# First routing of a mixture-of-experts and Mamba kernel: setup, logits, choice and norms rearranged

## The diff under test

- Setup issues only the gate, the first quarter of X and the gate's bias, and waits for none of them; the routing issues the other quarters and b1 and waits where each is used.
- TensorE makes 36 products whose output is not used, ahead of the first transpose; the logits' products read the gate 16 times over, so that 128 columns are streamed instead of 8, of which 8 are copied out.
- The choice is made for tiles 0 to 15 and then for tiles 16 to 31.
- The normalised rows have a buffer for all 8 groups; groups 5, 6 and 7 are normalised by ScalarE, the others by VectorE, and SyncE stores them in order ahead of the weights and the copy of X to sums.

```diff
         QUARTERS, HALVES = 4, 2
         Q = TT // QUARTERS
+        ON_ACT = (5, 6, 7)
+        WARM = 36
+        CHOSEN = [slice(0, TT // 2), slice(TT // 2, TT)]
...
-            def store(h):
-                for g in range(NX):
-                    sp.wait_ge(xn_ok, h * NX + (g + 1))
-                    sp.dma_start(xrows[bass.ds(h * (NX * 4 * P) + g * 4 * P, 4 * P), 0:D].rearrange("(t p) d -> p t d", p=P),
-                                 xn[:, g, :, :]).then_inc(xn_out[g], 16)
-
             if x_dram is None:
                 sp.wait_ge(xn_ok, 1)
-                sp.dma_start(xrows[TOKENS - CT:TOKENS, 0:D].rearrange("(t p) d -> p t d", p=P), xn[:, 0, :, :]).then_inc(xn_out[0], 16)
+                sp.dma_start(xrows[TOKENS - CT:TOKENS, 0:D].rearrange("(t p) d -> p t d", p=P), xn[:, 0, :, :]).then_inc(xn_out, 16)
             else:
-                for h in range(HALVES):
-                    for q in (2 * h, 2 * h + 1):
-                        sp.wait_ge(x_in[q], 16)
-                        sp.sem_inc(x_ready, 1)
-                    if h > 0:
-                        for g in range(NX):
-                            sp.wait_ge(xn_out[g], h * 16)
-                            sp.sem_inc(xn_free, 1)
-                    store(h)
-                for g in range(NX):
-                    sp.wait_ge(xn_out[g], HALVES * 16)
+                for q in range(1, QUARTERS):
+                    load_rows(sp, nc, C, X, x_dram, q)
+                sp.dma_start(C["b1"][:, :], b1).then_inc(setup_sem("b1_in"), 16)
+                for g in range(NG):
+                    if g in ON_ACT:
+                        sp.wait_ge(xn_late, ON_ACT.index(g) + 1)
+                    else:
+                        sp.wait_ge(xn_ok, g + 1)
+                    sp.dma_start(xrows[g * CT:(g + 1) * CT, 0:D].rearrange("(t p) d -> p t d", p=P), xn[:, g, :, :]).then_inc(xn_out, 16)
...
             for q in range(QUARTERS):
+                if x_dram is not None:
+                    sp.wait_ge(x_in[q], 16)
                 sp.dma_start(sums[q * Q * P:(q + 1) * Q * P, :].rearrange("(t p) d -> p t d", p=P),
...
-            def norm(h, quarter):
-                dve.wait_ge(rstd_ok, h * 2 + (quarter + 1))
-                for g in (2 * quarter, 2 * quarter + 1):
-                    dve.wait_ge(xn_free, h * NX + (g + 1))
-                    for a in range(4):
-                        last = normed(xn[:, g, a, :], h * (2 * Q) + (g * 4 + a))
-                    last.then_inc(xn_ok, 1)
-
-
-            bc = lambda a: a.unsqueeze(2).to_broadcast([P, TT, EXPERTS])
+            def norm(g):
+                dve.wait_ge(rstd_ok, g // 2 + 1)
+                for a in range(CTT):
+                    last = normed(xn[:, g, a, :], g * CTT + a)
+                last.then_inc(xn_ok, 1)
+
+            def chosen(n):
+
+                ts = CHOSEN[n]
+                bc = lambda a: a.unsqueeze(2).to_broadcast([P, TT // 2, EXPERTS])
+                dve.wait_ge(lg_ok, (n + 1) * NX + LG0)
+                dve.wait_ge(rstd_ok, 2 * n + 2)
+                link(V.tensor_tensor(lg[:, ts, :], lg[:, ts, :], bc(rstd[:, ts]), ALU.mult))
+                link(V.tensor_tensor(lg[:, ts, :], lg[:, ts, :], C["gb"][:, :].unsqueeze(1).to_broadcast([P, TT // 2, EXPERTS]), ALU.add))
+                choose(V, dve, link, C, dict(lg=lg, pr=pr, w1=w1, red=red), ts, sh_ok, ex_ok, n + 1)
+
             if x_dram is not None:
-                for h in range(HALVES):
-                    statistics(h * 2)
-                    statistics(h * 2 + 1)
-                    norm(h, 0)
-                    norm(h, 1)
-                dve.wait_ge(lg_ok, TT // 4 + LG0)
-                dve.wait_ge(rstd_ok, QUARTERS)
-                link(V.tensor_tensor(lg[:, :, :], lg[:, :, :], bc(rstd), ALU.mult))
-                link(V.tensor_tensor(lg[:, :, :], lg[:, :, :], C["gb"][:, :].unsqueeze(1).to_broadcast([P, TT, EXPERTS]), ALU.add))
-                choose(V, dve, link, C, dict(lg=lg, pr=pr, w1=w1, red=red), slice(0, TT), sh_ok, ex_ok, 1)
+                statistics(0)
+                statistics(1)
+                norm(0)
+                norm(1)
+                statistics(2)
+                norm(2)
+                norm(3)
+                statistics(3)
+                dve.wait_ge(gb_in, 16)
+                chosen(0)
+                norm(4)
+                chosen(1)
...
+                if q >= 2:
+                    qs = bass.ds(q * Q, Q)
+                    gp.wait_ge(rstd_ok, q + 1)
+                    G.tensor_tensor(shift[:, qs], nmean[:, qs], rs, ALU.mult).then_inc(shift_ok, 1)
...
-                for h in range(HALVES):
-                    for pair in range(0, NX, 2):
-                        for g in range(2):
-                            act.wait_ge(tp_ok, h * NX + (pair + g + 1 + TP0))
-                            nc.scalar.activation(xnT[:, g, :, :], PS[:, 2 * g:2 * g + 2, :], ACT.Copy).then_inc(xnT_ok, 1)
-                        for g in range(2):
-                            act.wait_ge(lgp_ok, h * NX + (pair + g + 1))
-                            nc.scalar.activation(lg[:, bass.ds(h * (NX * 4) + (pair + g) * 4, 4), :],
-                                                 PS[:, 4 + g, 0:4 * EXPERTS].rearrange("p (t e) -> p t e", e=EXPERTS),
-                                                 ACT.Copy).then_inc(lg_ok, 1)
-                act.wait_ge(sh_ok, 1)
-                nc.scalar.activation(lg[:, :, :], lg[:, :, :], ACT.Exp).then_inc(ex_ok, 1)
+                def exponentials(n):
+                    act.wait_ge(sh_ok, n + 1)
+                    nc.scalar.activation(lg[:, CHOSEN[n], :], lg[:, CHOSEN[n], :], ACT.Exp).then_inc(ex_ok, 1)
+
+                def norm(g):
+                    act.wait_ge(shift_ok, g // 2 - 1)
+                    for a in range(CTT):
+                        t = g * CTT + a
+                        last = nc.scalar.activation(xn[:, g, a, :], X[:, t, :], ACT.Identity, scale=rstd[:, t:t + 1], bias=shift[:, t:t + 1])
+                    last.then_inc(xn_late, 1)
+
+                for q in range(QUARTERS):
+                    for g in range(2):
+                        act.wait_ge(tp_ok, 2 * q + (g + 1 + TP0))
+                        nc.scalar.activation(xnT[:, g, :, :], PS[:, 2 * g:2 * g + 2, :], ACT.Copy).then_inc(xnT_ok, 1)
+                    for g in range(2):
+                        act.wait_ge(lgp_ok, 2 * q + (g + 1))
+                        nc.scalar.activation(lg[:, bass.ds((2 * q + g) * CTT, CTT), :],
+                                             PS[:, 4 + g, :].rearrange("p (t w) -> p t w", w=P)[:, :, 0:EXPERTS],
+                                             ACT.Copy).then_inc(lg_ok, 1)
+                    if q == 2:
+                        exponentials(0)
+                        norm(5)
+                exponentials(1)
+                norm(6)
+                norm(7)
...
+                pe.wait_ge(gate_in, 16)
                 pe.wait_ge(mean_set, 1)
                 for k in range(DK):
                     last = nc.tensor.matmul(PS[:, 6, 0:EXPERTS], ones[:, :], C["gate"][:, k, :], start=(k == 0), stop=(k == DK - 1))
                 last.then_inc(mean_ok, 1)
+                for _ in range(WARM):
+                    nc.tensor.matmul(PS[:, 7, 0:P], C["onesb"][:, :], C["upper"][:, :], start=True, stop=True)
...
-                                last = nc.tensor.matmul(PS[:, 4 + g, a * EXPERTS:(a + 1) * EXPERTS],
-                                                        xnT[:, g, k, a * P:(a + 1) * P], C["gate"][:, k, :],
+                                last = nc.tensor.matmul(PS[:, 4 + g, a * P:(a + 1) * P].rearrange("p (n e) -> p n e", e=EXPERTS),
+                                                        xnT[:, g, k, a * P:(a + 1) * P],
+                                                        C["gate"][:, k, :].unsqueeze(1).to_broadcast([P, P // EXPERTS, EXPERTS]),
                                                         start=(k == 0), stop=(k == DK - 1))
...
             rows(0, 1)
+            dve.wait_ge(sem_maker(nc, C, "s")("b1_in"), 16)
...
+def load_rows(sp, nc, C, X, x, q):
+
+    rows = TOKENS // 4
+    sp.dma_start(X[:, q * (TT // 4):(q + 1) * (TT // 4), :],
+                 x[q * rows:(q + 1) * rows, :].rearrange("(t p) d -> p t d", p=P)).then_inc(sem_maker(nc, C, "r0")(f"x_in{q}"), 16)
...
-            sp.dma_start(C["gate"][:, :, :], gate).then_inc(loaded, 16)
-            sp.dma_start(C["gb"][:, :], gate_b.to_broadcast([P, EXPERTS])).then_inc(loaded, 16)
-            sp.dma_start(C["b1"][:, :], b1).then_inc(loaded, 16)
-            for q in range(4):
-                rows = TOKENS // 4
-                sp.dma_start(X[:, q * (TT // 4):(q + 1) * (TT // 4), :],
-                             x[q * rows:(q + 1) * rows, :].rearrange("(t p) d -> p t d", p=P)).then_inc(sem_maker(nc, C, "r0")(f"x_in{q}"), 16)
-            sp.wait_ge(loaded, 48)
+            sp.dma_start(C["gate"][:, :, :], gate).then_inc(gate_in, 16)
```

(44 more changed lines are left out.)

## What the kernel has to compute

```python
def _L0_ffn_ref(h, gate_w, gate_b, W1, b1, W2, b2):
    ...
    x = h.reshape(Tt, Dm)
    logits = x @ gate_w.T + gate_b
    probs = jax.nn.softmax(logits, axis=-1)
    topk_prob, topk_idx = jax.lax.top_k(probs, K)
    y = jnp.zeros((Tt, Dm), dtype=h.dtype)
    for c in range(K):
        ...
        pos = jnp.take_along_axis(jnp.cumsum(oh, axis=0) - 1, idx[:, None], axis=1)[:, 0]
        keep = pos < CAP
        buf_idx = jnp.where(keep, idx * CAP + pos, n_slots)
        xbuf = jnp.zeros((n_slots, Dm), x.dtype).at[buf_idx].set(x, mode='drop')
        xb = xbuf.reshape(E, CAP, Dm)
        hmid = jax.nn.relu(jnp.einsum('ecd,edf->ecf', xb, W1) + b1[:, None, :])
        yb = jnp.einsum('ecf,efd->ecd', hmid, W2) + b2[:, None, :]
        ytok = yb.reshape(n_slots, Dm)[jnp.clip(buf_idx, 0, n_slots - 1)]
        y = y + ytok * (prb * keep.astype(prb.dtype))[:, None]
    return y.reshape(Bb, Ll, Dm)
...
x = x + 0.5 * _L0_ffn_ref(_layernorm(x, axis=-1), ...)
x = x + _L0_attn_ref(_layernorm(x, axis=-1), ...)
x = x + 0.5 * _L0_ffn_ref(_layernorm(x, axis=-1), ...)
```

## Baseline

| what | value |
| --- | --- |
| time, median of 3 runs | 1935.03 us (1923.74 to 1940.07) |
| the profiled execution, time | 1939.23 us |
| the profiled execution, span | 1937.4 us |
| TensorE matmul busy | 1675.3 us (86%) |
| VectorE busy | 1595.2 us (82%) |
| POOL (GpSimd) busy | 1345.4 us (69%) |
| ScalarE busy | 1003.5 us (52%) |
| DMA issues of X, 4 x 1024 KB | median 9.5 us from issue to landing |

### One profiled run, no edit

The page is one execution under the profiler, slowest core; times in us unless marked ns, Lnnn a source line. Parts: engine busy times, 40 slices in busy tenths (PEclk is TensorE's granted clock), DMA queues, the critical chain, the costliest instruction groups (busy, mean ns, idle before and its releaser), DMA issues. The chain is left out here.

```text
span 1937.4 us, 31442 instructions
## 1 busy us (share of the span) xinstructions
PE 1675.3 (86%) x10922; PEld 1397.6 (72%) x10924; DVE 1595.2 (82%) x2685; ACT 1003.5 (52%) x1703; POOL 1345.4 (69%) x845
## 2 busy tenths in 40 slices
PE   8399999996578689998989999898796699999996
PEld 8399999996245556656566665656774699999996
DVE  5677768666689999999999999999996677777764
ACT  2333333332376778687687778777652433333331
POOL 1157556547299899898989999898962366555555
PEclk9999999998679799899999999999797699999998
DMA  6554344333444444344444435444423744433341
GB/s 206 130 122 102 79 89 95 83 77 39 153 152 156 150 147 160 130 160 147 154 151 146 161 131 168 138 159 147 153 87 98 189 115 95 91 90 83 77 73 22
DMA packets 161100, 237.60 MB, mean 123 GB/s; under 512 B 29482, under 2 KB 85408, under 8 KB 160416
## 3 DMA queue, kind: packets, MB, share of 16 engines
q1 hardware_dynamic: 130208, 198.84, 31.6%
q0 software_dynamic: 30720, 36.53, 11.8%
HBM read 202.57 MB, written 38.34 MB: 124 GB/s over the span
## 5 line engine op out<-in xcount | busy, mean ns | idle before, releaser
L1558 POOL TENSOR_TENSOR m_dB<-m_DTU,m_BC 128x1024 f32<-128x1024 f32 x256 | 601.3, 2363 | 43.4 <-DVE m_HS L1684 39.9
L1684 DVE TENSOR_TENSOR_SCAN PS<-PS,m_ST,m_dB 128x512 f32<-128x512 f32 x400 | 496.8, 1274 | 15.4 <-POOL m_dB L1558 14.8
L1301 ACT ACTIVATE PS<-m_DT,m_A 128x512 f32<-128x512 f32 x512 | 332.2, 682 | 152.5 <-DVE m_ST L1700 151.9
L1276 PEld LDWEIGHTS PS<-keep_ident,m_G 128*128 128x128 f32 x2048 | 252.8, 149 | 90.0 <-issue 53.5
L1276 PE MATMUL PS<-keep_ident,m_G 128*128 128x128 f32 x2048 | 282.9, 287 | 17.7 <-DVE m_G L1691 15.9
L684 ACT ACTIVATE e_hh<-e_u 128x512 fp32r<-128x512 f32 x252 | 156.2, 633 | 265.5 <-DVE e_u L742 255.8
L625 PE MATMUL PS<-e_xh,e_wh 128*128 128x256 f32 x1008 | 290.2, 288 | 3.0 <-DVE e_xl L721 3.0
L625 PE MATMUL PS<-e_xl,e_wh 128*128 128x256 f32 x1008 | 284.4, 282 | 0.0
L625 PE MATMUL PS<-e_xh,e_wl 128*128 128x256 f32 x1008 | 284.4, 282 | 0.0
L643 PE MATMUL PS<-e_wh,e_hh 128*128 128x256 f32 x1008 | 281.3, 279 | 0.0
L643 PE MATMUL PS<-e_wl,e_hh 128*128 128x256 f32 x1008 | 280.2, 278 | 0.0
(11 more groups left out here) (256 smaller groups left out, 3189.8 us busy)
## 6 DMA issues: line engine op xcount, KB each, us to landing
m_BC<-bc_rows SPq DMA_DIRECT2D x512, 256.0 KB, 3.8
layer_raw<-w SPq DMA_DIRECT2D x64, 512.0 KB, 3.9
xrows<-r_xn SPq DMA_DIRECT2D x9, 512.0 KB, 4.0
keep_X<-x SPq DMA_DIRECT2D x4, 1024.0 KB, 9.5
sums<-keep_X SPq DMA_DIRECT2D x4, 1024.0 KB, 10.9
out<-keep_X SPq DMA_DIRECT2D x4, 1024.0 KB, 11.5
keep_X<-sums SPq DMA_DIRECT2D x3, 1024.0 KB, 15.4
e_xin<-xrows,e_gix POOLq DMA_INDIRECT x160, 3.2
```

Of the source, the lines that this page charges most:

```text
L1276: last = M(PS[:, B_Y + j, ts], G[:, m % NG, j, ts], C["ident"][:, :], is_transpose=True, start=False, stop=(s == DS - 1 and m == n and a = ...
L1301: return nc.scalar.activation(out, in_, func, **kw)
L1558: G_.tensor_tensor(dB[:, at % NDB, :, :], DTU[:, es, :], BC[:, s % NBC, 0:1, :].to_broadcast([P, 2, CT]), ALU.mult).then_inc(dB_ok, 1)
L1684: V.tensor_tensor_scan(HS[:, on_pool_before(n) % 2, :] if on_pool(n, j) else state(n, j), state(n, j), dB[:, (k * STEPS + n) % NDB, j, :], ...
```

## Timing with the edit

Change in run time: -0.48%.

Over 20 runs the changed kernel takes 1923.45 us (median, 1919.03 to 1927.74) against 1935.24 us (1923.72 to 1940.07); the ratio is 0.9952, with a 95% interval of 0.9936 to 0.9967. By medians that is 11.8 us. The ratio goes by all runs, and says 0.48% of 1935, or 9.3 us; the two differ because some executions of the kernel before take only 1924 us.

A forecast was written before the change was run, and what follows sets the result against it. One chain up to 58.78 us, TensorE's transposes and logits at the lower clock, then VectorE's choice, sets the start of everything after. Terms 7 - 2 + 0.5 + 3, about 9 us less, gave 1926 us, range 1912 to 1938.

The forecast's parts named there:

- Transposes, 4 x 1.7 = 7 us less: TensorE's transposes in the first routing: a raised clock takes each from 228 ns to some 120 ns, 7 us less.
- Logits' products, "no gain there": TensorE's logit products in the first routing: streaming 16 times the columns, estimated at 213 ns, as now, so no gain.
- New gaps, about 2 us: TensorE in the first routing: waiting for ScalarE's 1 us copies gives back about 2 us.
- norms on ScalarE buy nothing by themselves: First routing: VectorE waits for the last logits anyway, so moving norms to ScalarE gains nothing by itself.
- Earlier start, 0.5 us: Setup: no wait for four X issues, mostly offset by the warming products; first transpose about 0.5 us sooner.
- Choice in halves, 3 us: VectorE's choice: only one half stays behind the last logits, 5 us instead of 8.15, 3 us less.
- The danger, a clock that stays low and wide products of 427 ns, 1959 us: TensorE's first routing: stage grows 27 us, less 3 for the choice; about 1959 us; slower by over 1% given 0.08.

## Review

### Why the forecast of 1926 us came near, and where its steps failed

The forecast was about 9 us less, within 1%: TensorE's clock in the first routing would rise, transposes fall, and half of the choice leave the end. Measured were 9.3 us by the ratio (0.9952, interval 0.9936 to 0.9967) and 11.8 by the medians. The main cause is the clock, as forecast, though the forecast put its gain on the transposes alone. In the kernel before, TensorE turns tiles and multiplies by an 8-column gate without a gap from 9.7 to 50.4 us, at the lower of its two clock levels in the trace, and everything behind waits for the last logits; in the changed kernel it runs at the higher one for most of that stretch, and the last logits come at 39.0 us. With the 36 unused products and the wide gate alone, put into the kernel before, the time was 1924.83 us (0.9959, 0.9938 to 0.9980), against 1923.45 us for the whole change: the clock gives nearly all of it. Transposes, and the weight loads of a quarter's products, in the kernel before:

```profile
9.69 3.65 PE L396 MATMUL PS<-keep_ident,keep_X 128*128 128x128 f32 x16
...
12.92 6.95 PEld L406 LDWEIGHTS PS<-keep_gate,r_xnT 128*128 128x128 f32 x32
```

Point by point, up to the one-hot of the chosen experts, the first operation behind the choice (45.03 us instead of 58.78):

- **Transposes, 4 x 1.7 = 7 us less: right in size.** 16 take 1.91 us instead of 3.65, in the first quarter 2.74; the sum is 6.1 us.
- **Logits' products, "no gain there": wrong, and the largest miss.** They were taken at 213 ns for each of a quarter's 32 records at the higher clock, the time that 8 columns take at the lower one. They take 3.84/32 = 120 ns: 27.3 us became 3 x 3.84 + 5.46 = 17.0, or 10.3 less. The price fits a product and not a record: a quarter has 16 products of two records each, and a product of 128 columns takes 3.84/16 = 240 ns at the higher level and 2 x 213 = 427 ns at the lower one, where one of 8 columns takes as long. With 8 columns at the higher clock a quarter took 3.74 us, so the width itself costs 0.1 us. The trace of the kernel before had a hint: 6.95 us of weight loads in 6.83 us of products (second row above) suggest that the columns don't set the pace. The Trainium skill, page "FP8 and Floating Point Precision", section "TensorE Precision Notes", says that true FP32 makes four passes through the array; worked out from that page and the 2.4 GHz of the Trainium skill's page "TensorE: Matmul & The Clock Gate", section "What's actually happening", an estimate is 4 x 128 / 2.4 = 213 ns for a product of 128 columns, and the measured 240 ns come near it.
- **New gaps, about 2 us: wrong in kind and size.** They take 6.1 + 10.3 - 9.72 = 6.7 us of the stretch from the first transpose to the choice, 9.72 being by how much that stretch got shorter. Three short gaps of 0.24 us and one wait of 5.26 us are 6.0 of it; the other 0.7 is overlap of neighbouring records, which is larger in the kernel before. The wait is for ScalarE, which has the exponential and a norm ahead of the last quarter's copies in program order. Behind it the products took 5.46 instead of 3.84 us, most of it at the lower clock; the 10.3 above already bear that. The forecast said that norms on ScalarE buy nothing by themselves; that with the early exponential they would hold up TensorE it missed. With the copies put first the gap vanished, the last logits came at 32.4 us instead of 39.0 and the one-hot at 41.6 instead of 45.0; the whole kernel took 1921.46 us, too near to 1923.45 to call it faster.
- **Earlier start, 0.5 us: too small**, 1.68 us by the trace. Without the unused products it would be 2.7: the first transpose came at 7.02 us instead of 9.69.
- **Choice in halves, 3 us: near**, 2.35 us, as half an operation costs 0.29 us and not half of 0.42.
- **The sum** of the trace is 13.75 us at the one-hot, not 9. The forecast came nearer to the time than its terms by luck: the miss on the products (10.3 us of gain left out) and the miss on the gaps (4.7 us of loss left out) point opposite ways, and the kernel before doesn't always take its long time. Over 31 runs it took 1923.86 to 1941.62 us, and in a second trace of it the clock rose by itself in the last quarter's transposes, with the one-hot at 55.8 instead of 58.8 us.
- **The danger, a clock that stays low and wide products of 427 ns, 1959 us:** not seen, and priced too high. Even without the unused products the clock rose within the first quarter and stayed up until the wait for ScalarE (1923.91 us). And at the lower level, in the changed kernel's last quarter, a record of the wide products took 213 ns, as with 8 columns, so by that price a low clock would have added nothing to the time of the kernel before. With the unused products but 8 columns the clock fell back in the second quarter, and the time was 1928.53 us.

So of the two parts of the change that bear on the clock, the width is the one that counts: with it alone the clock stayed up, with the unused products alone it fell back. Of the rest the choice in halves and the early start are mostly spent on the wait at ScalarE: 13.75 us at the one-hot with all of it, 12.7 with the clock alone.

What stays open: why the stretch with the Mamba layer, whose code is the same everywhere, took from 1067.8 to 1072.9 us in eight traces; whether the kernel before owes its executions of 1924 us to the clock alone; and what the rest of the change gives by itself, as the changed kernel without unused products and width had its clock rise by itself in the trace (1927.25 us, ratio 0.9976, 0.9950 to 1.0002).

### What to carry to other kernels

A TensorE that is busy without a gap can still run at its lower level: price its rows (columns over time) before trusting the busy share, and where narrow products between transposes lose the clock, try to widen what they stream; it cost 0.1 us in 3.8 here and took much of the luck out of the times (1919 to 1928 us instead of 1924 to 1942). Check whether a price belongs to a product or to a record of the trace: here a product was two records, and 10.3 us of gain hung on it. When work is moved to an engine that runs in program order, look at what now stands ahead of the operation that another engine waits for: here an exponential and a norm issued too early cost a wait of 5.26 us, and the higher clock for most of the 5.46 us behind it. A forecast that adds up well can still be made of terms that miss in opposite ways, so compare term by term with the trace, not by the total.

### What the runs showed of the hardware

The granted clock of a trace reads 1.00 until its first change is recorded, whatever the level. The same 84 products, with the same 10.44 us of busy time, in the kernel before and then in the changed one (a window in us, busy us of PE, PEld, DVE, ACT and POOL, then the granted clock PEclk, DMA share, GB/s):

```profile
72.00:85.00 13.00, 10.44 (x84) 8.87 (x84) 11.22 (x12) 12.13 (x35) 0.00 (x0) 1.00 0.01 2
```

```profile
58.00:71.00 13.00, 10.44 (x84) 8.88 (x84) 11.47 (x13) 12.04 (x36) 0.00 (x0) 0.50 1.15 240
```

The first reads 1.00, the second 0.50, and the durations show that both ran at the lower level: in either kernel two products of 160 columns and one of 80 take 0.33 us there, 1.2 columns per ns. In the trace of the kernel before the row reads 1.00 throughout the routing, where the clock was low.

A TensorE that is busy throughout can have its clock swing. In the kernel with neither unused nor wide products it rose near 18.2, 25.1 and 31.9 us, after 16 transposes that ended at 17.7, 24.7 and 31.8, and fell near 14.8, 21.7 and 28.5 us, after 32 products of 8 columns that ended at 14.6, 21.5 and 28.4. In the second trace of the kernel before it rose in the transposes themselves, between 42.67 and 42.84 us. It doesn't rise behind every such stretch: in the first trace of that kernel all four took 3.65 us and the products 6.83. The Trainium skill, page "TensorE: Matmul & The Clock Gate", section "Part 4: PE-mode transpose", says that the full clock doesn't engage for a transpose, which doesn't count as activity in the same way as a product; these traces don't agree, as the clock rose in or right behind transposes and fell behind narrow products, and between wide products transposes ran at the higher level (1.91 us for 16).
